# A diffusion-transformer block on one core: the key product and the second group of probability transposes change places on TensorE

## The chip, the core and the metric

The kernel runs on one core of one Trainium2 chip. The metric is device time in microseconds (us) for one execution of the whole program. Five engines run their own instruction streams and meet at semaphores: TensorE (PE in the profile; its weight loads are listed as PEld), VectorE (DVE), ScalarE (ACT), GpSimd (POOL) and SyncE (SP), which here only issues DMAs.

## The reference

One transformer block with conditioned layer norms, for x of 128 batches x 32 tokens x 128 features in float32, 16 heads of 8 features, and a feed-forward width of 512:

```python
ada = (c @ W_ada + b_ada)[:, None, :]
shift1, scale1, gate1, shift2, scale2, gate2 = jnp.split(ada, 6, axis=-1)
h = _layernorm(x) * (1.0 + scale1) + shift1
Q, K, V = ((h @ W + b).reshape(B, N, NHEAD, HEAD_DIM) for W, b in ((Wq, bq), (Wk, bk), (Wv, bv)))
scores = jnp.einsum('bqhd,bkhd->bhqk', Q, K) / np.sqrt(HEAD_DIM)
attn = jax.nn.softmax(scores, axis=-1)
attn_out = jnp.einsum('bhqk,bkhd->bqhd', attn, V).reshape(B, N, D_MODEL) @ Wo + bo
x = x + gate1 * attn_out
h = _layernorm(x) * (1.0 + scale2) + shift2
return x + gate2 * (jax.nn.gelu(h @ W1 + b1, approximate=False) @ W2 + b2)
```

## The kernel before, in words

The 4096 tokens are cut into NS = 8 tiles of 512 (16 batches each). A tile t is two pairs of 128-token groups, n = 2t and 2t+1. The order of every engine's work is written out by hand; no planner sets it. After a hand-written start, each engine runs seven rounds `attend(t)`, t = 1 to 7, and then a stage of feed-forward rounds `feed(t)`. Only the attention rounds are touched.

In one round of attention TensorE works on several tiles at once. The first half: the transposes of the probabilities of pair n-1 (L405, in two groups of four, `prob_transposes(n-1, 0)` and `(n-1, 1)`), transposes of a gated branch (L443) and of the normalized x of tile t+2 (L350), the query product of tile t+1 (L356 to L358, in round 7 an up-projection in its place), then `values(n-1)` (probabilities times values, 64 small matmuls, L419) and `scores(n+1)` (32 matmuls, L395). The second half: `prob_transposes(n, 0)`, `attn_transposes(t-1)` (L432), the value product of tile t+1 (`project_v`), `prob_transposes(n, 1)`, the key product of tile t+2 (`project_k`, rounds 1 to 5 only), `out_project(t-1)` (L437), `values(n)`, `scores(n+2)`. TensorE takes its stream in order, so an instruction whose semaphore is not there yet holds all that stands behind it.

Each of the three products is `split_product` (L353): h and the weights are split in a high and a low part in a rounded float32 format, and three matmuls of 128 x 512 (L356, L357, L358) sum w_lo h_hi, w_hi h_lo and w_hi h_hi. The second needs h_lo.

`project_k(t+2)` waits (L360 to L366) for `k_ready` (ScalarE has emptied the bank ps_k of the tile before) and for `hlo_ready`, count t+1: h_lo of tile t+2. The chain to that h_lo begins in the same round: VectorE takes the row maxima and subtracts them (`less_max(n)`, L804 and L808), adds attention into x (L849), scales the transposed x (`scale_h(t+2)`, L788); GpSimd adds the shift (`shift(t+2)`, L292); ScalarE rounds to h_hi (`high_of_h(t+2)`, L687); GpSimd subtracts to h_lo (`low_of_h(t+2)`, L296).

All probability transposes go to one bank, ps_p. ScalarE copies it to probT after each group of four (`take_probT`, L673), and the next group of transposes waits for that copy (L402). `values(n)` waits for both copies of its pair (L412).

ScalarE's second half, in order: `take_probT(n, 0)`, `take_attnT(t-1)` (L679), `take_probT(n, 1)`, `exps(n+1)` (the exponential, L667), `mask_k(t+2)` (L651, two activations that take the key product out of ps_k into kTm), and in round 1 also the rounding of the feed-forward weights (L691). SyncE then copies kTm into the masked form kexp with eight DMAs (`expand_k`, L212), behind four DMAs that place the values (`expand_v`, L223); `scores` of tile t+2 waits for kexp at the end of the next round (L386).

Of the kernel before, what the change touches and what calls it, by code (L numbers as in the profile page):

```python
# [12 lines left out]
def dit_block(nc, x, cond, W_ada, b_ada, Wq, bq, Wk, bk, Wv, bv, Wo, bo, W1, b1, W2, b2, out):  # L13
# [28 lines left out]
    with ExitStack() as ctx:  # L42
# [300 lines left out]
        def _(pe):  # L343
            def xn_transposes(u):
                pe.wait_ge(xn_ready, u)
                if u > 1:
                    pe.wait_ge(h_scaled, u - 1)
                for j in range(SB):
                    c = slice(j * P, (j + 1) * P)
                    last = nc.tensor.transpose(ps_x[:, c], xn[u % 2][:, c], ident[:, :])  # L350
                last.then_inc(xnT_ps, 1)

            def split_product(bank, weights, own, u, done):  # L353
                w_hi, w_lo = weights
                hi, lo = h_hi[u % 2][:, :], h_lo[u % 2][:, :]
                nc.tensor.matmul(bank, w_lo[:, own], hi, start=True, stop=False)  # L356
                nc.tensor.matmul(bank, w_hi[:, own], lo, start=False, stop=False)  # L357
                nc.tensor.matmul(bank, w_hi[:, own], hi, start=False, stop=True).then_inc(done, 1)  # L358

            def project_k(t):  # L360
                if t == 2:
                    pe.wait_ge(wlo_ready, 3)
                    pe.wait_ge(k0_act, 4)
                else:
                    pe.wait_ge(k_ready, t - 2)
                pe.wait_ge(hlo_ready, t - 1)  # L366
                split_product(ps_k[:, :], (wk_hi, wk_lo), slice(0, D), t, k_ps)

            def project_q(t):
                pe.wait_ge(vx_ready, t)  # L370
                split_product(ps_q[:, :], (wq_hi, wq_lo), slice(0, D), t, q_ps)

            def project_v(t):
                pe.wait_ge(q_ready, t - 1)
                split_product(ps_q[:, :], (wv_hi, wv_lo), slice(0, D), t, v_ps)

            def scores(n):
                t, p = n // 2, n // 2 % 2
                if t < 2:
                    pe.wait_ge(q_early, min(n + 1, 3))  # L380
                    pe.wait_ge(k0_act, n + 1)
                    if n == 0:
                        pe.wait_ge(k0_dve, 1)
                elif n % 2 == 0:
                    pe.wait_ge(q_ready, t - 1)
                    pe.wait_ge(kexp_in[p], kexp_count(t))  # L386
                if n:
                    pe.wait_ge(dif_ready, n)
                for j in range(2):
                    for b in range(Q4):  # L390
                        for r in range(RT):
                            q = slice((n % 2 * 2 + j) * P + b * N, (n % 2 * 2 + j) * P + (b + 1) * N)
                            rows = slice(r * RP, (r + 1) * RP)
                            o = r * T + j * HR * N
                            last = nc.tensor.matmul(ps_s[b * N:(b + 1) * N, o:o + HR * N], qT[p][rows, q],  # L395
                                                    kexp[p][rows, :, q], start=True, stop=True)
                last.then_inc(s_ps, 1)

            def prob_transposes(n, j):
                pe.wait_ge(prob_ready, n + 1)  # L400
                if n or j:
                    pe.wait_ge(probT_ready, 2 * n + j)  # L402
                for g in range(HQ):
                    o = g // 2 * T + j * HR * N + g % 2 * P
                    last = nc.tensor.transpose(ps_p[:, g * P:(g + 1) * P], prob[n % 2][:, o:o + P], ident[:, :])  # L405
                last.then_inc(probT_ps, 1)

            def values(n):
                t, p = n // 2, n // 2 % 2
                if n % 2 == 0:  # L410
                    pe.wait_ge(vexp_in[p], vexp_count(t))
                pe.wait_ge(probT_ready, 2 * n + 2)  # L412
                if n:
                    pe.wait_ge(attn_ready, n)
                for j in range(2):
                    for b in range(Q4):
                        for g in range(HQ):
                            o = j * OW + g * Q4 * VW
                            last = nc.tensor.matmul(ps_o[b * N:(b + 1) * N, o:o + Q4 * VW],  # L419
                                                    probT[n % 2][:, j, g * P + b * N:g * P + (b + 1) * N],  # L420
                                                    vexp[p][:, :, ((n % 2 * 2 + j) * Q4 + b) * HQ + g, :],
                                                    start=True, stop=True)
                last.then_inc(o_ps, 1)

            def attn_transposes(t):
                pe.wait_ge(attn_ready, 2 * t + 2)
                if t:
                    pe.wait_ge(x2_ready, t)
                else:
                    pe.wait_ge(obias_ready, 1)  # L430
                for j in range(SB):
                    last = nc.tensor.transpose(ps_b[:, j * P:(j + 1) * P], attn[t % 2][:, j, :], ident[:, :])  # L432
                last.then_inc(attnT_ps, 1)

            def out_project(t):
                pe.wait_ge(attnT_ready, t + 1)
                nc.tensor.matmul(ps_b[:, :], wo_sb[:, :], attnT[:, :], start=True, stop=True).then_inc(wo_ps, 1)  # L437

            def branch_transposes(t):
                pe.wait_ge(z_ready, t + 1)  # L440
                for j in range(SB):
                    c = slice(j * P, (j + 1) * P)
                    last = nc.tensor.transpose(ps_b[:, c], zT[:, c], ident[:, :])  # L443
                last.then_inc(zT_ps, 1)

            def up(t, c):
                if c == 0:
                    pe.wait_ge(hlo_ready, t - 1 + NS)
                if t:
                    pe.wait_ge(hid_ready, t * FC - FC + c + 1)  # L450
                split_product(ps_ff[c], (w1_hi, w1_lo), slice(c * P, (c + 1) * P), t, ff_ps)
# [90 lines left out]
            def attend(t):  # L542
                n = 2 * t
                prob_transposes(n - 1, 0)
                if t > 1:
                    branch_transposes(t - 2)
                xn_transposes(t + 2)
                prob_transposes(n - 1, 1)
                if t + 1 < NS:
                    project_q(t + 1)  # L550
                else:
                    pe.wait_ge(ff_wlo_ready, 2)
                    pe.wait_ge(k_ready, NS - 2)
                    pe.wait_ge(hlo_ready, NS - 1)
                    up(0, 0)
                values(n - 1)
                scores(n + 1)

                prob_transposes(n, 0)
                attn_transposes(t - 1)  # L560
                if t + 1 < NS:
                    project_v(t + 1)
                prob_transposes(n, 1)
                if t + 2 < NS:
                    project_k(t + 2)
                if t + 1 == NS:
                    pe.wait_ge(vx_ready, NS)
                    up(0, 1)
                out_project(t - 1)
                values(n)  # L570
                if t + 1 < NS:
                    scores(n + 2)

            for t in range(1, NS):
                attend(t)
# [486 lines left out]
```

## Time and profile before

| what | value |
|---|---|
| three timed runs | 178.67, 176.56, 178.87 us; median 178.67 |
| the profiled execution, its device time | 177.03 us |
| its span in the trace | 175.2 us |
| busy in the span: PE | 155.7 us (89%) |
| DVE | 143.7 us (82%) |
| ACT | 115.6 us (66%) |
| POOL | 96.3 us (55%) |
| mean granted TensorE clock | 0.99 of full speed |
| key products per execution at the changed place | 5 |

The span is the time from the first to the last instruction that the trace shows; the device time is 1.83 us longer. A row of the timeline reads: start, duration, engine, line, operation, output and inputs with shapes, the count of merged instructions, and in brackets how long the engine sat idle before it and what released it. The start of a matmul to the start of the next one is what it takes of TensorE's stream; the listed duration also has its pipelined tail.

### The profile page before, as it was taken

The numbers are of one execution on the slowest core, as the hardware profiler recorded it, in microseconds if no ns is written. First come the engines' busy times: TensorE is split into PE (matmuls) and PEld (weight loads), VectorE is DVE, ScalarE is ACT, GpSimd is POOL, SyncE is SP. The second block draws the span as 40 slices with busy tenths as digits, with TensorE's granted clock in tenths as the row PEclk, the third lists the DMA queues.
The fourth block names the chain that finished last, engine by engine and source line by source line (L and its number), as shares of the span: only waits on it lengthen the run. The fifth ranks groups of instructions, "written<-read, shape, count | busy, mean of one in ns | idle before, by whom it ended". The sixth has DMA issues, their size and how long they took to land.

```text
span 175.2 us, 5344 instructions
## 1 busy us (share of the span) xinstructions
PE 155.7 (89%) x2121; PEld 116.2 (66%) x2121; DVE 143.7 (82%) x325; ACT 115.6 (66%) x188; POOL 96.3 (55%) x99
## 2 busy tenths in 40 slices
PE   1488486889999999999999999999989989999992
PEld 0454255367777786867777877688758867888860
DVE  2798964799999989999999899967697839778763
ACT  2339279487858376665684644986957867988960
POOL 7339953618429856182390652893275988964100
PEclk9999997899999999999999999999999999999999
DMA  4940172036353452444615520000002202102212
GB/s 145 271 110 0 33 199 81 14 77 100 71 80 65 87 90 54 79 66 85 94 33 95 82 66 5 7 0 4 0 0 60 64 0 60 50 10 60 64 42 78
DMA packets 13286, 11.29 MB, mean 64 GB/s; under 512 B 1727, under 2 KB 11214, under 8 KB 13262
## 3 DMA queue, kind: packets, MB, share of 16 engines
q1 hardware_dynamic: 12126, 10.17, 26.8%
q10 hardware_dynamic: 1136, 0.79, 1.5%
q8 instruction: 17, 0.28, 0.7%
q14 instruction: 7, 0.06, 0.1%
HBM read 3.35 MB, written 2.10 MB: 31 GB/s over the span
## 4 chain that ended last, share of the span: by engine, by line
PE 70%; POOL 10%; DVE 6%; ACT 5%; issue 4%; DMA 2%; SPq 1%; POOLq 0%
PE ps_o L419 14%; PE ps_p L405 9%; PE ps_s L395 9%; PE ps_b L437 4%; PE ps_q L356 2%; PE ps_q L358 2%; PE ps_x L350 2%; PE ps_q L357 2%; POOL hT L292 2%; POOL xn L287 2%; ACT kexp L642 2%; PE ps_b L443 2%; PE ps_k L356 2%; POOL rstd L261 2%; PE ps_b L432 2%
## 5 line engine op out<-in xcount | busy, mean ns | idle before, releaser
L292 POOL TENSOR_TENSOR hT<-hT,adaT 128x512 f32<-128x512 f32 x15 | 18.4, 1225 | 41.1 <-DVE hT L788 41.1
L673 ACT ACTIVATE probT<-ps_p 128x512 f32<-128x512 f32 x32 | 19.2, 599 | 27.8 <-PE ps_p L405 27.8
L844 DVE TENSOR_TENSOR hid_lo<-hid,hid_hi 128x512 fp32r<-128x512 f32 x32 | 23.8, 746 | 9.7 <-ACT hid L699 9.6
L419 PEld LDWEIGHTS ps_o<-vexp,probT 128*32 128x32 f32 x1024 | 23.7, 111 | 11.5 <-issue 8.1
L419 PE MATMUL ps_o<-vexp,probT 128*32 128x36 f32 x1024 | 25.5, 200 | 2.7 <-ACT probT L673 2.7
L296 POOL TENSOR_TENSOR h_lo<-hT,h_hi 128x512 fp32r<-128x512 f32 x14 | 18.0, 1284 | 17.4 <-ACT h_hi L687 17.4
L804 DVE TENSOR_REDUCE smax<-ps_s 128x32 f32<-128x1024 f32 x16 | 19.6, 1223 | 2.5 <-PE ps_s L395 2.3
L405 PE MATMUL ps_p<-ident,prob 128*128 128x128 f32 x128 | 20.2, 280 | 0.8 <-ACT probT L673 0.7
L395 PE MATMUL ps_s<-kexp,qT 64*32 64x256 f32 x512 | 18.9, 408 | 1.7 <-DVE qT L933 1.7
L261 POOL TENSOR_TENSOR rstd<-var,minus_half 128x4 f32<-128x4 f32 (+1 forms) x17 | 17.0, 1005 | 5.8 <-DVE var L780 4.8
L405 PEld LDWEIGHTS ps_p<-ident,prob 128*128 128x128 f32 x128 | 14.1, 140 | 9.2 <-issue 7.5
L808 DVE TENSOR_TENSOR sdif<-ps_s,smax 128x1024 f32<-128x1024 f32 x16 | 19.6, 1224 | 0.6
L667 ACT ACTIVATE prob<-sdif 128x1024 f32<-128x1024 f32 x16 | 16.9, 1058 | 2.0 <-DVE sdif L808 2.0
L287 POOL TENSOR_TENSOR xn<-xn,rstd 128x512 f32<-128x512 f32 x15 | 17.1, 1141 | 1.2
L284 POOL TENSOR_TENSOR xn<-x_sb,mv 128x512 f32<-128x512 f32 x15 | 16.9, 1127 | 0.0
L768 DVE BATCH_NORM_STATS2 bn<-x_sb 128x6 f32<-128x128 f32 x64 | 14.3, 276 | 1.4 <-DMA x_sb<-in_x_dram 1.4
L687 ACT ACTIVATE h_hi<-hT 128x512 fp32r<-128x512 f32 x14 | 8.9, 638 | 8.5 <-POOL hT L292 8.4
L395 PEld LDWEIGHTS ps_s<-kexp,qT 64*32 64x32 f32 x512 | 8.2, 112 | 5.9 <-DVE qT L933 2.7
L698 ACT ACTIVATE hid_hi<-ps_s,biasT 128x512 fp32r<-128x512 f32 x16 | 11.0, 686 | 1.0 <-PE ps_s L358 0.8
L642 ACT ACTIVATE kexp<-ps_k,kbias,kmask 128x256 f32<-128x256 f32 x24 | 11.3, 607 | 0.0
L699 ACT ACTIVATE hid<-ps_s,biasT 128x512 f32<-128x512 f32 x16 | 11.0, 690 | 0.0
L788 DVE TENSOR_TENSOR hT<-ps_x,adaT 128x512 f32<-128x512 f32 x15 | 10.2, 680 | 1.0 <-PE ps_x L350 1.0
(157 smaller groups left out, 345.1 us busy)
## 6 DMA issues: line engine op xcount, KB each, us to landing
kexp<-kTm SPq DMA_DIRECT2D x48, 64.0 KB, 2.3
vexp<-vx SPq DMA_DIRECT2D x32, 72.0 KB, 2.0
x_sb<-in_x_dram SPq DMA_DIRECT2D x7, 256.0 KB, 5.2
out_dram<-x_sb SPq DMA_DIRECT2D x7, 256.0 KB, 2.3
w_sb<-in_L_cond_W_dram SPq DMA_DIRECT2D x2, 256.0 KB, 4.2
x_sb<-in_x_dram SPq DMA_DIRECT2D x2, 128.0 KB, 2.9
wada_sb<-in_L_cond_W_ada_dram ACTq DMA_DIRECT2D x1, 256.0 KB, 5.4
wada_sb<-in_L_cond_W_ada_dram ACTq DMA_DIRECT2D x1, 128.0 KB, 3.1
```

Source lines behind the costliest of these rows:

```text
L261: pool.tensor_tensor(rstd[:, c], var[:, c], minus_half[:, 0:c.stop - c.start], ALU.pow).then_inc(rstd_ready, 1)
L284: pool.tensor_tensor(xn3, x3, along_features(mv[:, c, 0]), ALU.subtract).then_inc(xn_sub, 1)
L287: pool.tensor_tensor(xn3, xn3, along_features(rstd[:, c]), ALU.mult).then_inc(xn_ready, 1)
L292: pool.tensor_tensor(h, h, ada(SHIFT2 if u >= NS else SHIFT1, u % NS), ALU.add).then_inc(h_ready, 1)
L296: pool.tensor_tensor(h_lo[u % 2][:, :], hT[u % 2][:, :], h_hi[u % 2][:, :], ALU.subtract).then_inc(hlo_ready, 1)
L395: last = nc.tensor.matmul(ps_s[b * N:(b + 1) * N, o:o + HR * N], qT[p][rows, q], kexp[p][rows, :, q], start=True, stop=True)
L405: last = nc.tensor.transpose(ps_p[:, g * P:(g + 1) * P], prob[n % 2][:, o:o + P], ident[:, :])
L419: last = nc.tensor.matmul(ps_o[b * N:(b + 1) * N, o:o + Q4 * VW], probT[n % 2][:, j, g * P + b * N:g * P + (b + 1) * N], vexp[p][:, :, ((n ...
L673: nc.scalar.activation(probT[n % 2][:, j, :], ps_p[:, :], ACT.Copy).then_inc(probT_ready, 1)
L804: nc.vector.tensor_reduce(smax[n % 2][:, :], heads, axis=AX.X, op=ALU.max).then_inc(max_ready, 1)
L808: nc.vector.tensor_tensor(pair_heads(sdif[n % 2]), heads, smax[n % 2][:, :].unsqueeze(2).to_broadcast([P, 2 * H, N]), ALU.subtract).then_i ...
L844: nc.vector.tensor_tensor(hid_lo[:, c, :], hid[:, c, :], hid_hi[:, c, :], ALU.subtract).then_inc(hid_lo_ready, 1)
```

## The change

In the second half of rounds 1 to 7 the calls `prob_transposes(n, 1)` and `project_k(t + 2)` change places in TensorE's stream. The key product (and its two waits) then stands directly behind the value product, and the second group of probability transposes behind both, directly ahead of `out_project(t - 1)`. In rounds 6 and 7 there is no key product, so their order stays as it was. No instruction is added or removed, and the streams of the other engines stay.

```diff
@@ -560,9 +560,9 @@
                 attn_transposes(t - 1)
                 if t + 1 < NS:
                     project_v(t + 1)
-                prob_transposes(n, 1)
                 if t + 2 < NS:
                     project_k(t + 2)
+                prob_transposes(n, 1)
                 if t + 1 == NS:
                     pe.wait_ge(vx_ready, NS)
                     up(0, 1)
```

## Rows read from the trace of the kernel before

**Rows 1.** The page, chain that ended last, shares of the span by engine.
```profile
PE 70%; POOL 10%; DVE 6%; ACT 5%; issue 4%; DMA 2%; SPq 1%; POOLq 0%
```

**Rows 2.** Windows, rounds 2 and 4: length, busy (instructions) per engine, clock, DMA share, GB/s.
```profile
46.81:58.57 11.76, 11.76 (x240) 8.74 (x232) 11.35 (x23) 7.40 (x11) 6.65 (x7) 1.00 0.42 75
...
70.09:81.62 11.53, 11.53 (x240) 8.71 (x232) 10.75 (x21) 7.42 (x11) 5.37 (x5) 1.00 0.42 74
```

**Rows 3.** Waits from 41 to 104 us: total, times, longest (us).
```profile
DVE smax L804 <- PE ps_s L395: 1.9, 8, 0.3
```

**Rows 4.** Timeline, TensorE, round 4, second half, from the second group of transposes.
```profile
77.00 0.60 PE L405 MATMUL ps_p<-ident,prob 128*128 128x128 f32 x4
...
77.35 0.48 PE L356 MATMUL ps_k<-h_hi,wk_lo 128*128 128x512 f32 x1
...
78.14 1.02 PE L437 MATMUL ps_b<-attnT,wo_sb 128*128 128x512 f32 x2
...
79.09 1.57 PE L419 MATMUL ps_o<-vexp,probT 128*32 128x36 f32 x64
```

**Rows 5.** Timeline, GpSimd, h_lo of rounds 1, 2 and 4.
```profile
40.67 1.28 POOL L296 TENSOR_TENSOR h_lo<-hT,h_hi 128x512 fp32r<-128x512 f32 x1 [0.74 <-ACT h_hi L687]
...
52.89 1.29 POOL L296 TENSOR_TENSOR h_lo<-hT,h_hi 128x512 fp32r<-128x512 f32 x1 [0.74 <-ACT h_hi L687]
...
75.82 1.28 POOL L296 TENSOR_TENSOR h_lo<-hT,h_hi 128x512 fp32r<-128x512 f32 x1 [0.74 <-ACT h_hi L687]
```

**Rows 6.** Timeline, TensorE, the same place in rounds 1 and 2.
```profile
42.19 0.60 PE L405 MATMUL ps_p<-ident,prob 128*128 128x128 f32 x4
...
53.72 0.60 PE L405 MATMUL ps_p<-ident,prob 128*128 128x128 f32 x4
54.32 0.47 PE L356 MATMUL ps_k<-h_hi,wk_lo 128*128 128x512 f32 x1
...
56.04 1.57 PE L419 MATMUL ps_o<-vexp,probT 128*32 128x36 f32 x64
```

**Rows 7.** Timeline, TensorE, round 6, without a key product: transposes, out-projection, values.
```profile
100.06 0.60 PE L405 MATMUL ps_p<-ident,prob 128*128 128x128 f32 x4
100.49 1.02 PE L437 MATMUL ps_b<-attnT,wo_sb 128*128 128x512 f32 x2
101.45 1.58 PE L419 MATMUL ps_o<-vexp,probT 128*32 128x36 f32 x64
```

**Rows 8.** Timeline, TensorE, a split product directly behind another one, and what follows it.
```profile
120.96 0.40 PE L356 MATMUL ps_k<-h_hi,w_lo 128*128 128x512 f32 x1
...
121.66 0.60 PE L432 MATMUL ps_b<-ident,attn 128*128 128x128 f32 x4
```

**Rows 9.** Timeline from 142.5 us, a split product that waits for h_lo.
```profile
142.80 1.26 POOL L296 TENSOR_TENSOR h_lo<-hT,h_hi 128x512 fp32r<-128x512 f32 x1 [0.74 <-ACT h_hi L687]
...
144.11 0.19 PEld L356 LDWEIGHTS ps_k<-h_hi,w_lo 128*128 128x128 f32 x1 [1.00 <-POOL h_lo L296]
144.12 0.50 PE L356 MATMUL ps_k<-h_hi,w_lo 128*128 128x512 f32 x1 [0.76 <-POOL h_lo L296]
```

**Rows 10.** Timeline, ScalarE, the end of round 1, and rounds 4 to 5.
```profile
45.66 1.14 ACT L691 ACTIVATE w_hi<-w_sb 128x512 fp32r<-128x512 f32 x2
47.51 0.60 ACT L673 ACTIVATE probT<-ps_p 128x512 f32<-128x512 f32 x1 [0.70 <-PE ps_p L405]
...
77.64 0.60 ACT L673 ACTIVATE probT<-ps_p 128x512 f32<-128x512 f32 x1 [0.49 <-PE ps_p L405]
...
79.08 1.44 ACT L651 ACTIVATE kTm<-ps_k,kbias,kmask 128x512 f32<-128x512 f32 x2
82.31 0.60 ACT L673 ACTIVATE probT<-ps_p 128x512 f32<-128x512 f32 x1 [1.80 <-PE ps_p L405]
```

**Rows 11.** Timeline, SyncE's issues of kexp in round 4, and the scores that need them.
```profile
81.19 6.72 SPq L212 DMA_DIRECT2D kexp<-kTm  x8
...
92.12 1.09 PE L395 MATMUL ps_s<-kexp,qT 64*32 64x256 f32 x32
```

**Rows 12.** Windows of two microseconds around the one fall of the clock.
```profile
28.00:30.00 2.00, 2.00 (x75) 1.72 (x77) 0.36 (x1) 2.00 (x5) 0.89 (x1) 0.66 0.04 9
30.00:32.00 2.00, 2.00 (x33) 0.90 (x18) 1.90 (x10) 2.00 (x5) 2.00 (x3) 0.50 0.00 0
...
36.00:38.00 2.00, 1.42 (x10) 0.98 (x11) 1.97 (x2) 1.85 (x4) 0.00 (x0) 1.00 0.35 82
```

## Prediction

> **What bounds the kernel now.** I read the chain of waits first: 70% of the span's last-ending chain is TensorE [rows 1]. The question is then whether TensorE has any slack in the stage that is changed, so I cut that stage into rounds with the windows view. Round 4 takes 11.53 us and TensorE is busy for 11.53 of them; round 2 takes 11.76 and is as full [rows 2]. VectorE, the next candidate, is busy 10.75 us of round 4, and in the list of waits it is VectorE that waits for TensorE's scores, 8 times, 1.9 us in all [rows 3]. So from round 3 on TensorE's stream sets the pace, and whatever is inserted into that stream is paid in full. The timeline of the second half is what the sum is read from: in round 4 the second group of transposes starts at 77.00, the key product at 77.35, the out-projection at 78.14, the values at 79.09 [rows 4].
>
> **What moves.** TensorE's stream is in order, so the key product brings its two waits to the earlier place and holds everything behind it, the transposes included. The wait for the emptied bank ps_k is long met: ScalarE empties it a round earlier. The wait for h_lo is not. In round 4 h_lo is finished at 75.82 + 1.28 = 77.10 [rows 5], and the key product would now like to start where the transposes started, at 77.00 [rows 4]. In rounds 3 and 5 the distances are the same to 0.02 us. In round 2 h_lo ends at 52.89 + 1.29 = 54.18 and the slot is at 53.72; there the key product already waited before, since it began 0.60 behind the transposes (54.32) and not 0.35 as in round 4 [rows 5, 6]. In round 1 h_lo ends at 41.95 and the slot is at 42.19: no wait [rows 5, 6].
>
> **What a release costs.** Two rows bound the time from the end of h_lo to the first matmul that waited for it: 0.14 in round 2 (54.18 to 54.32) [rows 5, 6], and 0.06 late in the kernel (144.06 to 144.12) [rows 9]. I take 0.14, from the same product in the same stage. The key product then starts at 54.32 in round 2, a wait of 0.60 (low end 0.52); in round 4 at 77.24, a wait of 0.24 (low end 0.16); likewise in rounds 3 and 5.
>
> **What the changed neighbours cost.** Without any wait the swap is neutral. Before, from the transposes to the values: 0.35 + 0.79 + 0.95 = 2.09 [rows 4]. After: a split product directly behind another one takes 0.70 (120.96 to 121.66) [rows 8], and transposes with the out-projection behind them take 1.39 to the values (100.06 to 101.45) [rows 7]: 0.70 + 1.39 = 2.09. In a round with a wait the product does not follow directly, and takes what it took behind the transposes, 0.77 in round 2 and 0.79 in round 4 (low end 0.70). That is why a waiting round pays some 0.08 on top of its wait.
>
> The rounds: round 1, 0. Round 2: 0.60 + 0.77 + 1.39 = 2.76 against 56.04 - 53.72 = 2.32 before [rows 6], so +0.44. Rounds 3, 4, 5: 0.24 + 0.78 + 1.39 = 2.41 against 2.09, +0.32 each. **Sum: 0.44 + 3 x 0.32 = +1.40 us.** With both low ends (release 0.06, no loss of adjacency) it is 0.29 + 3 x 0.16 = +0.77. For the high end I let each of the four waiting products lose one whole weight load more, 0.19 [rows 9]: +2.16.
>
> In the waiting row the weight load starts at 144.11 and its matmul 0.01 later [rows 9], so the load costs hardly anything after a wait. The Trainium skill (TensorE: Matmul & The Clock Gate, Part 2, Step-by-step) says that loads are hidden because TensorE pulls them ahead of matmuls in flight. By that rule alone a product held by a semaphore loses this cover and should pay its load; the sum would be +2.16. The trace sides with the lower value.
>
> **Does the round give it back?** I expect not. The chain that makes h_lo starts from the scores at the end of the round before, so it moves with TensorE: a wait of 0.24 in one round shifts the h_lo of the next by as much, and does not shrink or grow. VectorE waits for TensorE at the start of the half-rounds [rows 3], so it cannot pull ahead. The later stage hangs on the values of the last round and shifts as a whole.
>
> **What gets late elsewhere, and why I cost it at nothing.** The second copy of probabilities on ScalarE comes 1.02 later by the clock (pT at 78.02 and not 77.00), 0.70 later against TensorE's own shift of 0.32. Is the copy still in time for the values? It starts 0.64 behind the first transpose and lasts 0.60 [rows 4, 10], so it is over 1.24 after it; TensorE wants the values 1.39 after it [rows 7]. Cover 0.15, none of it lost. Behind the copy on ScalarE stand the exponential and the two activations that empty ps_k; they slip by the same 0.70. ScalarE has 1.80 idle before the next copy [rows 10], so 1.1 remains. Round 1 is tighter: the weight rounding ends at 46.80, becomes 47.50, and the next copy wants to start at 47.51 [rows 10]. That cover is gone to the hundredth, and I cost it at 0 to 0.05. On SyncE the eight kexp issues start at 81.19; they may now start when ScalarE is done, 79.08 + 1.44 + 1.02 = 81.54, 0.03 later than before after taking off the shift. They end near 88.3, the scores need them at 92.44 (92.12 shifted) [rows 11]: 4 us of cover. Value placement, GpSimd and VectorE see no change in order.
>
> **From the sum to a time.** The profiled execution took 177.03 us for a span of 175.2; with +1.40 it would be 178.4. Its time lies 1.64 below the median of the three runs (178.67), and these spread from 176.56 to 178.87. The four executions together centre on 177.8, and I put the forecast there: 177.8 + 1.4 = **179.2 us**. A measurement of this kernel can tell about 2%, 3.6 us, from no change; 1.4 us (0.8%) is inside it.
>
> **The rivals.**
> *A. No stall: the time does not move (177.8).* If the granting of the wait overlaps the value product's last matmul, or h_lo comes 0.1 to 0.2 earlier by chance of the run, rounds 3 to 5 are neutral as worked out above, and only round 2 pays its 0.2 to 0.4. For it: the missed margin is only 0.10 (77.10 against 77.00). Against it: four rounds repeat it to 0.02 us. Chance 0.12.
> *B. Slower by over 2%: the ScalarE queue becomes the bound.* Place: the exponential and ps_k's emptying sit behind the later copy. If the slip of 0.70 exceeds the idle time, the next round's first copy, the transposes that wait for its bank and the query product come late. It decides from a slip of 1.80 [rows 10]; for 2% each of the five rounds must lose 0.71, a slip of 2.5. With that price the time is 177.8 + 1.4 + 5 x 0.4 = 181.2 at a slip of 2.2, and 182.7 at 2.5. For it: round 1 has no cover left. Against it: in rounds 2 to 5 it needs three times the slip I find. Chance 0.04.
> *C. Slower by the clock.* The one fall of the granted clock, to 0.66 and 0.50 over 28 to 32 us (half is its lower level, 1.2 GHz), cost about 2 x 0.34 + 2 x 0.50 = 1.7 us [rows 12]. If the new waits brought one such fall per round, 5 x 1.7 + 1.4 gives 187.7; with one fall in all, 180.9. Against it: from 36 to 38 us TensorE was busy 1.42 of 2.00 and the clock stayed at 1.00 [rows 12]; the changed rounds stay busy for over 95%. The Trainium skill (TensorE: Matmul & The Clock Gate, A second HAM failure mode) reports a kernel whose frequent short pauses between groups of matmuls made the clock swing; by that rule this change would be a loss of several us. Chance 0.03.
> *D. A gain.* The bank ps_k is filled earlier, which could free ScalarE or SyncE sooner; but ScalarE empties it behind the exponential, which now comes later. If the low ends of all neighbour costs held and no wait came, 177.8 - 0.4 = 177.4. Chance 0.04.
>
> **How the numbers follow.** The forecast has 0.77, A 0.12, B 0.04, C 0.03, D 0.04. The forecast's own range is +0.8 to +2.2 on a base between 176.6 and 178.9, which gives 177.4 to 181.1; A and D lie at 177.4 to 178.2 and are mostly in it. I give 177.2 to 181.0. Faster by over 2% needs something that no row supports: 0.02. Slower by over 2%: B's and C's stronger halves and the spread of the runs, 0.06. Within 2%: 0.92.
>
> **What would show each step.** In the profile after: the key product at 0.06 to 0.14 behind the end of h_lo in rounds 2 to 5, with idle time on the weight load put down to GpSimd's h_lo, and none in round 1; round length 11.85 in rounds 3 to 5 (11.53 before) and about 12.2 in round 2; the distance from the second transposes to the values 1.39 in all rounds; ScalarE idle about 1.1 before the next round's first copy. The forecast is wrong if rounds 3 to 5 stay at 11.53 (A), if the transposes of a round's start wait for ScalarE (B), if the clock column shows less than 1.00 behind 40 us (C), or if the later stages take up the shift.

## The result and the profile after

Over 22 runs each the changed kernel has a median of 179.26 us (177.63 to 180.56) and the kernel before one of 177.71 us (175.06 to 179.82): +1.55 us. The ratio is 1.013, with a 95% interval of 1.0098 to 1.0163. (It counts only runs within 1.5% of the fastest of their own kernel, which leaves out 12 of the 22 before and one of the 22 after, so it lies above the ratio of all medians, 1.009.) A second set of runs of the same kernel, below, gave 1.007 (1.003 to 1.011). So the change makes the kernel slower by about 1%, inside the 2% that count as the same.

The page of the changed kernel, busy time and the chain that ended last, beside [rows 1]:

```profile
PE 157.6 (88%) x2121; PEld 117.2 (66%) x2121; DVE 143.8 (81%) x325; ACT 115.3 (65%) x188; POOL 96.3 (54%) x99
...
PE 69%; POOL 10%; DVE 7%; ACT 5%; issue 5%; DMA 2%; SPq 1%; POOLq 0%; ACTq 0%
```

The picture is unchanged: TensorE is still the chain. The difference shows only when the stage is cut into rounds. Windows, rounds 2 and 4, beside [rows 2]:

```profile
48.82:60.67 11.85, 11.77 (x240) 8.63 (x232) 10.77 (x22) 8.06 (x13) 7.09 (x7) 1.00 0.42 76
72.50:84.35 11.85, 11.77 (x240) 8.63 (x232) 10.83 (x21) 7.42 (x11) 5.36 (x5) 1.00 0.43 77
```

Round 4 takes 11.85 and not 11.53 us; rounds 3 and 5 take 11.83 and 11.84. TensorE is now idle for 0.08 of rounds 2 and 4. Round 2 takes 11.85 where it took 11.76, and round 6, without a key product, 10.83 to 10.84 in both kernels. The timeline of round 4, all engines, shows the place, beside [rows 4, 5]:

```profile
78.22 1.28 POOL L296 TENSOR_TENSOR h_lo<-hT,h_hi 128x512 fp32r<-128x512 f32 x1 [0.74 <-ACT h_hi L687]
...
79.18 0.40 PE L358 MATMUL ps_q<-h_hi,wv_hi 128*128 128x512 f32 x1
...
79.62 0.19 PEld L356 LDWEIGHTS ps_k<-h_hi,wk_lo 128*128 128x128 f32 x1 [0.49 <-issue]
79.65 0.47 PE L356 MATMUL ps_k<-h_hi,wk_lo 128*128 128x512 f32 x1
...
80.43 0.60 PE L405 MATMUL ps_p<-ident,prob 128*128 128x128 f32 x4
...
80.86 1.02 PE L437 MATMUL ps_b<-attnT,wo_sb 128*128 128x512 f32 x2
...
81.82 1.58 PE L419 MATMUL ps_o<-vexp,probT 128*32 128x36 f32 x64
```

The value product's last matmul starts at 79.18 and frees its slot 0.23 later (the spacing of matmuls of this shape in an unheld stream), at 79.41. The key product starts at 79.65: 0.24 late, 0.15 behind the end of h_lo (78.22 + 1.28 = 79.50). Transposes to values take 81.82 - 80.43 = 1.39, as in [rows 7].

Reading the list of waits takes care here. From 41 to 106 us it has these lines, of which the second answers to [rows 3]:

```profile
DVE smax L804 <- PE ps_s L395: 2.8, 10, 0.3
PEld ps_k L356 <- issue: 1.9, 4, 0.5
```

The wait is there, four times and 1.9 us in all on the weight load, but its releaser is called "issue", not GpSimd. The matmul row has no bracket at all, since the pipelined tail of the product before (0.40 long where its slot is 0.23) covers most of the gap. One who looked for idle time of PE by GpSimd would have found nothing. The distance from the end of h_lo to the next start is what gives it away.

ScalarE, timeline of round 4 to 5, beside [rows 10]:

```profile
81.06 0.60 ACT L673 ACTIVATE probT<-ps_p 128x512 f32<-128x512 f32 x1 [1.50 <-PE ps_p L405]
...
82.50 1.44 ACT L651 ACTIVATE kTm<-ps_k,kbias,kmask 128x512 f32<-128x512 f32 x2
85.04 0.60 ACT L673 ACTIVATE probT<-ps_p 128x512 f32<-128x512 f32 x1 [1.10 <-PE ps_p L405]
```

Its idle time before the next copy has gone from 1.80 to 1.10.

**Where the 3.1 us between the two spans come from.** The span went from 175.2 to 178.3, but 2.10 of that lie ahead of the changed place: the first transposes of the attention output start at 43.08 and not at 40.98. From there to the same transposes in round 6 it is 101.96 - 43.08 = 58.88 against 98.92 - 40.98 = 57.94: the change costs 0.94 in this trace. The windows show what differs in the start stage. The granted clock of the kernel before fell once [rows 12]; that of the changed kernel fell twice:

```profile
22.00:24.00 2.00, 2.00 (x6) 0.99 (x5) 0.00 (x0) 0.00 (x0) 1.28 (x1) 0.50 0.56 144
...
36.00:38.00 2.00, 2.00 (x10) 1.73 (x8) 1.93 (x8) 0.42 (x1) 0.00 (x0) 0.50 0.50 115
```

Both kernels have the same instructions there, and the traces below show falls at other times or none. So they belong to the run, not to the code. How much of the 2.10 they make is argued, not isolated: a_late_hlo and b_late_hlo, with no fall, reach the same transposes at 40.63 and 40.37; a_act1, with only the first of the two falls (20 to 26 us), at 42.11; the changed kernel, with both, at 43.08. They can also account for a good part of the spread of some 3 us among runs of one kernel: of the twelve runs of a_again the four with a mean clock of 1.00 took 177.36 to 178.13 us, the eight below it 178.30 to 179.75.

### The profile page after: what moved, and what is told of

Its sections match the earlier page's. It is cut to its first block, busy times and chain, and to the rows that moved or that the text cites. A ratio compares the mean times of both kernels' runs of the same rounds, so it can differ in the third digit from the quotient of the medians.

```text
span 178.3 us, 5344 instructions
## 1 busy us (share of the span) xinstructions
PE 157.6 (88%) x2121; PEld 117.2 (66%) x2121; DVE 143.8 (81%) x325; ACT 115.3 (65%) x188; POOL 96.3 (54%) x99
## 4 chain that ended last, share of the span: by engine, by line
PE 69%; POOL 10%; DVE 7%; ACT 5%; issue 5%; DMA 2%; SPq 1%; POOLq 0%; ACTq 0%
PE ps_o L419 14%; PE ps_p L405 10%; PE ps_s L395 7%; PE ps_b L437 4%; PE ps_k L356 3%; PE ps_q L358 2%; PE ps_q L356 2%; PE ps_x L350 2%; PE ps_q L357 2%; POOL hT L292 2%; POOL xn L287 2%; ACT kexp L642 2%; PE ps_b L443 2%; POOL rstd L261 2%; DMA bias_rows<-in_L_cond_bv_dram 2%
## 5 line engine op out<-in xcount | busy, mean ns | idle before, releaser
L405 PE MATMUL ps_p<-ident,prob 128*128 128x128 f32 x128 | 21.1, 290 | 0.5 <-ACT probT L673 0.3
L405 PEld LDWEIGHTS ps_p<-ident,prob 128*128 128x128 f32 x128 | 14.9, 146 | 9.7 <-issue 8.1
L395 PE MATMUL ps_s<-kexp,qT 64*32 64x256 f32 x512 | 17.6, 384 | 1.7 <-DVE qT L933 1.7
```

## The experiments

The theory: TensorE's stream is full; the key product now arrives ahead of h_lo and waits for it with everything behind it. The rivals: the slip on ScalarE costs the time, or the new neighbours on TensorE do. The lengths of rounds below run from the attention transposes (L432) of one round to those of the next, or from first transposes to first transposes; both agree to 0.02 us where nothing else is said. The kernels traced in a single execution (a_late_hlo 178.65 us, b_late_hlo 176.70, a_act1 180.00, a_act3 180.15, a_split_values 177.12) are read by their rounds and not by their times. Where a kernel has added lines, the line numbers in its rows are shifted by a few.

**1. The wait taken away, the order kept (a_low_last).**

```diff
-                pe.wait_ge(hlo_ready, t - 1)
-                split_product(ps_k[:, :], (wk_hi, wk_lo), slice(0, D), t, k_ps)
+                pe.wait_ge(hhi_ready, t - 1)
+                hi, lo = h_hi[t % 2][:, :], h_lo[t % 2][:, :]
+                nc.tensor.matmul(ps_k[:, :], wk_lo[:, :], hi, start=True, stop=False)
+                nc.tensor.matmul(ps_k[:, :], wk_hi[:, :], hi, start=False, stop=False)
+                pe.wait_ge(hlo_ready, t - 1)
+                nc.tensor.matmul(ps_k[:, :], wk_hi[:, :], lo, start=False, stop=True).then_inc(k_ps, 1)
```

> The kernel after, with the three matmuls of the key product reordered: the two that need only h_hi first, the wait for h_lo only ahead of the third. Theory (the wait for h_lo is the whole cost): h_lo comes 0.24 behind the value product's end, the third matmul is due 0.46 behind it, so the wait is hidden; rounds 3 to 5 go from 11.84 back to 11.53 us, round 2 to 11.6 or less, and the time to within 0.3 us of the kernel before. Rival (the slip on ScalarE, or the new neighbours on TensorE, cost the time): the order of the streams is still the new one, so rounds 3 to 5 stay at 11.8 and the time about 1.3 us above the kernel before.

Measured: 177.78 us, ratio 1.0015 (0.9983 to 1.0048). Windows, round 4:

```profile
71.01:82.52 11.51, 11.51 (x239) 8.71 (x232) 10.74 (x22) 7.43 (x11) 5.36 (x5) 1.00 0.42 75
```

Rounds 3 to 5 are at 11.51 to 11.52, even 0.01 to 0.02 under the kernel before, with the new order and the new timing of ScalarE. In round 2 (11.70, where I had expected 11.6 or less) h_lo came at 55.18 and the third matmul, due at 54.93 + 0.23 = 55.16, still waited a little:

```profile
54.71 0.39 PE L368 MATMUL ps_k<-h_hi,wk_lo 128*128 128x512 f32 x1
...
55.24 0.50 PE L371 MATMUL ps_k<-h_lo,wk_hi 128*128 128x512 f32 x1
```

It is the wait for h_lo, then, and neither rival: both their causes are still in this kernel.

**2. The same edit in the kernel before (b_low_last).** The diff is the same, on the old order.

> The kernel before, with the same reordered key product. Theory: rounds 3 to 5 had no wait in the kernel before, so they stay at 11.53 us; where round 2 waited 0.25 for h_lo, that wait goes (round 2 at 11.53 instead of 11.76), and the time moves by at most -0.3 us, not to be told from none. Rival (reordering the three matmuls is itself a gain, by changed neighbours or weight loads): rounds 3 to 5 fall below 11.53.

Measured: 177.30 us against 177.71, ratio 0.9975 (0.9937 to 1.0013), not to be told from none. Rounds 3 to 5 stay at 11.53, round 2 takes 11.53 to 11.54 where the kernel before had 11.76. Reordering the three matmuls gains nothing by itself; it only hides a wait where there is one.

**3. More wait, in both orders (a_late_hlo, b_late_hlo).**

```diff
                 shift(t + 2)
+                if t >= 3:
+                    rstd_units(t + 5)
                 low_of_h(t + 2)
                 if t < 3:
                     rstd_units(*((3,), (4, 5), (6, 7))[t])
-                else:
-                    rstd_units(t + 5)
```

> The kernel after, with GpSimd's reciprocal root of the same round put ahead of h_lo from round 3 on, so h_lo comes one such operation (about 1.0 us) later. Theory: the wait is fully exposed, so rounds 3 to 5 grow by the whole 1.0 us, from 11.84 to about 12.8. Rival (the wait is only partly exposed or TensorE is held by something else): they grow by clearly less than 0.8.

> The kernel before, with the same operation of about 1.0 us ahead of h_lo from round 3 on. Theory: the key product's slot is 0.35 later here, which leaves 0.11 to 0.2 of slack behind h_lo, so rounds 3 to 5 grow by about 0.8 (to 12.35), some 0.45 less in total length than the kernel after with the same delay. Rival (h_lo is not what holds the key product): rounds 3 to 5 stay at 11.53.

Measured, rounds 3 to 5: 12.04 to 12.06 in the new order (+0.21), 11.62 to 11.63 in the old one (+0.10). Both expectations missed, and the dose was the reason: GpSimd used to stand idle for 0.74 between the shift and h_lo, and most of the added 1.0 fits in there. Round 4 of the new order, then of the old:

```profile
76.66 1.28 POOL L296 TENSOR_TENSOR h_lo<-hT,h_hi 128x512 fp32r<-128x512 f32 x1
...
78.09 0.47 PE L356 MATMUL ps_k<-h_hi,wk_lo 128*128 128x512 f32 x1 [0.28 <-POOL h_lo L296]
```

```profile
75.55 1.29 POOL L296 TENSOR_TENSOR h_lo<-hT,h_hi 128x512 fp32r<-128x512 f32 x1
...
76.99 0.47 PE L356 MATMUL ps_k<-h_hi,wk_lo 128*128 128x512 f32 x1
```

With a wait of 0.45 the matmul's row does name GpSimd's h_lo: the gap is now longer than the tail of the product before. Counted from the half-round's first transposes (76.01 here, 77.78 in the changed kernel), h_lo starts 0.65 and not 0.44 behind: 0.21 later, and the round grows by 0.21. In the old order the same 0.21 costs 0.10, so the old order had 0.11 of slack, as [rows 4, 5] give (77.35 against 77.10 + 0.14). With this measured dose, worked out afterwards, the theory's arithmetic holds on both sides. The growth of less than 0.8 that was the rival's number in the new order came from the dose, not from a wait that was only partly exposed.

**4. The changed kernel once more (a_again).** No edit.

> The kernel after once more, unchanged, for the size of the change with a second set of runs and a second trace. Theory: its rounds 3 to 5 take 11.84 us again, and round 2 takes 11.85 if TensorE comes to the second half of round 1 as late as in the first trace (42.6 us) and 12.2 if it comes there at about 40 us; the median lies 1.1 to 1.6 us above the kernel before. Rival (part of the first difference was the start stage of the one trace and not the change): the median lies less than 0.7 above it.

Measured: 178.88 us against 177.95, ratio 1.007 (1.003 to 1.011). The medians lie 0.93 apart, below the 1.1 to 1.6 that I expected and above the rival's 0.7. Rounds 3 to 5 take 11.85 to 11.86. Round 2 takes 12.05, though TensorE came to the second half of round 1 at 40.3, for which I had stated 12.2; and round 1 takes 11.77 where the kernel before had 11.60. From round 1 to round 6 it is 59.38 us, 1.44 above the kernel before. Rounds 1 and 2 together take 23.82, against 23.36 before (11.60 + 11.76). Three other traces have the new order and unchanged code in these two rounds, and there the sum is 23.83 (a_late_hlo), 23.79 (a_act1) and 23.81 (a_act3); only the first trace of the changed kernel has 23.36 (11.51 + 11.85). Round 1 had been costed at no wait; timeline:

```profile
40.56 1.28 POOL L296 TENSOR_TENSOR h_lo<-hT,h_hi 128x512 fp32r<-128x512 f32 x1 [0.74 <-ACT h_hi L687]
...
41.81 0.40 PE L358 MATMUL ps_q<-h_hi,wv_hi 128*128 128x512 f32 x1
...
41.95 0.19 PEld L356 LDWEIGHTS ps_k<-h_hi,wk_lo 128*128 128x128 f32 x1 [0.18 <-issue]
...
42.24 0.39 PE L356 MATMUL ps_k<-h_hi,wk_lo 128*128 128x512 f32 x1
```

h_lo ends at 41.84 and the slot is at 41.81 + 0.23 = 42.04, so it is in time by 0.20, and still the product starts 0.20 late. In back-to-back matmuls that nothing holds, a weight load can start with the matmul before it, 0.23 ahead of its own (the next two loads here do). This one started 0.14 after that point, and its matmul 0.29 behind the load. That is no fixed price. The same place in a_late_hlo, with h_lo 0.22 ahead of the slot:

```profile
41.60 0.40 PE L358 MATMUL ps_q<-h_hi,wv_hi 128*128 128x512 f32 x1
41.72 0.19 PEld L356 LDWEIGHTS ps_k<-h_hi,wk_lo 128*128 128x128 f32 x1 [0.16 <-issue]
...
41.84 0.40 PE L356 MATMUL ps_k<-h_hi,wk_lo 128*128 128x512 f32 x1
```

Here the load is 0.12 behind the same point and the matmul starts on time. In a_act3 (h_lo 0.21 ahead, load 0.14 behind) it is on time too, and in a_act1 (0.23 ahead, load 0.12 behind) it is 0.18 late. What decides between the two outcomes the traces do not show.

**5. Load on ScalarE (a_act1, a_act3).**

```diff
                 if t + 2 < NS:
                     mask_k(t + 2)
+                if t >= 3:
+                    for i in range(3):
+                        nc.scalar.activation(spare[:, i * T:(i + 1) * T], w1_sb[:, :], ACT.Copy)
```

(a_act1 has one activation.)

> The kernel after with one more activation of 128 x 512 (0.6 us) on ScalarE behind the emptying of ps_k, from round 3 on. Theory: ScalarE has 1.10 us idle there after the change, so nothing moves: rounds 3 to 5 stay at 11.84. Rival (the slip on ScalarE is what the change costs, its queue is at its limit): rounds 3 to 5 grow by up to 0.5 each.

> The kernel after with three such activations (about 1.7 us) from round 3 on. Theory: 1.10 of them are covered by ScalarE's idle time, the rest, 0.5 to 0.7, delays the next round's first copy and reaches TensorE: rounds 4 and 5 and the ones behind them without a key product show it as far as ScalarE's cover goes, so rounds 4 and 5 take 12.3 to 12.5 us. Rival (the copies have more slack than the idle time shows): they stay below 12.0.

ScalarE in round 4 to 5 of a_act1, and in round 3 to 4 of a_act3:

```profile
83.30 0.63 ACT L743 ACTIVATE spare<-w_sb 128x512 f32<-128x512 f32 x1
84.51 0.60 ACT L674 ACTIVATE probT<-ps_p 128x512 f32<-128x512 f32 x1 [0.58 <-PE ps_p L406]
```

```profile
70.05 1.67 ACT L743 ACTIVATE spare<-w_sb 128x512 f32<-128x512 f32 x3
71.61 0.59 ACT L674 ACTIVATE probT<-ps_p 128x512 f32<-128x512 f32 x1
```

With one activation rounds 3 to 5 stay at 11.84 to 11.85. ScalarE has room: its idle time before the next copy has only shrunk, from 1.10 to 0.58. So rival B is out. (The whole run took 180.0 us; the same extra work also stands in rounds 6 and 7, ahead of the first gelu.) With three, ScalarE is late for the copy and the first halves grow by 0.35 (scores to scores 5.63, was 5.28). I expected 12.3 to 12.5 in rounds 4 and 5. From first transposes to first transposes they took 11.87 and 11.89, below the 12.0 that the rival had named. Its reason, more slack in the copies, is not the one: the second halves had become shorter, 6.25 instead of 6.56, because the wait for h_lo was gone. In round 6, which has no such wait, the round grew by 0.34 (11.17, was 10.83). A delay in the first half and the wait for h_lo do not add up.

**6. The opposite: a shorter first half (a_split_values).**

```diff
-                pe.wait_ge(probT_ready, 2 * n + 2)
+                pe.wait_ge(probT_ready, 2 * n + 1)
                 if n:
                     pe.wait_ge(attn_ready, n)
                 for j in range(2):
+                    if j:
+                        pe.wait_ge(probT_ready, 2 * n + 2)
```

> The kernel after, with values() split: its first 32 matmuls wait only for the first copy of probabilities, the second copy is waited for ahead of the last 32. That takes some 0.15 us of waiting out of the first half of each round. Theory (the chain to h_lo hangs on the scores at the round's start and on VectorE, not on TensorE's position in the first half): the key product's slot comes 0.15 earlier, h_lo does not, the wait grows by what the first half gained, and rounds 3 to 5 stay within 0.05 of 11.84; rounds 6 and 7 without a key product shrink by 0.1 to 0.15 (10.83 to about 10.70). Rival (h_lo moves with TensorE): rounds 3 to 5 shrink by the same 0.1 to 0.15.

Rounds 3 to 5: 11.84. Round 6 without a key product: 10.77 (was 10.83). The first halves became shorter by 0.06 (5.22, was 5.28; in round 7 as well), and in rounds 3 to 5 the wait took it back. Timeline of round 4:

```profile
75.44 1.29 POOL L296 TENSOR_TENSOR h_lo<-hT,h_hi 128x512 fp32r<-128x512 f32 x1 [0.74 <-ACT h_hi L689]
...
76.88 0.47 PE L356 MATMUL ps_k<-h_hi,wk_lo 128*128 128x512 f32 x1
```

The value product's last matmul started at 76.33, so the slot was at 76.56 and the wait 0.32, against 0.24. The theory's number for rounds 3 to 5 holds; the gain of 0.1 to 0.15 that I gave for rounds 6 and 7 was 0.06.

**7. Two versions meant to be faster (c_first_half, b_split_values).** c_first_half is b_low_last with the query product ahead of the second transposes of the first half:

```diff
                 prob_transposes(n - 1, 0)
-                if t > 1:
-                    branch_transposes(t - 2)
-                xn_transposes(t + 2)
-                prob_transposes(n - 1, 1)
                 if t + 1 < NS:
                     project_q(t + 1)
...
+                prob_transposes(n - 1, 1)
+                if t > 1:
+                    branch_transposes(t - 2)
+                xn_transposes(t + 2)
                 values(n - 1)
```

> A version that may beat both: the kernel before with the key product reordered as in b_low_last, and in the first half of a round the query product put ahead of prob_transposes(n-1, 1), the transposes of the gated branch and of x behind them. Theory: the same rule, that TensorE's stream is full and only its waits can be taken out. Two waits of the first half go: some 0.07 for the first copy of probabilities and 0.15 for the second, so a round takes 11.35 to 11.45 us, in six rounds 0.6 to 1.0 us; total 0.5 to 1.3 us below the kernel before. Rival (the later transposes of x delay h_lo and VectorE): rounds of 11.6 or more, and a time above the kernel before.

Measured: 178.11 us against 177.95, ratio 1.0026 (0.9992 to 1.0061), rounds of 11.64 to 11.65 (round 1 11.70): the expectation failed, and the rival's 11.6 or more came. Timeline, first half of round 4:

```profile
70.59 0.66 PE L409 MATMUL ps_p<-ident,prob 128*128 128x128 f32 x4
...
71.29 0.60 ACT L677 ACTIVATE probT<-ps_p 128x512 f32<-128x512 f32 x1 [1.80 <-PE ps_p L409]
...
72.03 0.63 PE L409 MATMUL ps_p<-ident,prob 128*128 128x128 f32 x4
...
73.46 1.58 PE L423 MATMUL ps_o<-vexp,probT 128*32 128x36 f32 x64
```

From the first to the second transposes it is 1.44, exactly as in the kernel before: that distance is set by the one bank ps_p and its copy, whatever TensorE does in it. Behind the second transposes there was now more work than the copy needs (1.43 to the values, where the old order took 1.31). The rival's reason, a late h_lo, is not the cause: h_lo ends 7.01 behind the round's first transposes (77.60), as in the kernel before, and its matmul starts at 78.53.

b_split_values is b_low_last with values() split as in 6.

> The candidate for a version that beats both: the kernel before, with the key product reordered as in b_low_last and values() split as in a_split_values. Theory: with the h_lo wait hidden, the 0.15 us of the first half is a gain in every round: 11.53 to about 11.40, in seven rounds 0.7 to 1.0 us, on top of the 0.2 of b_low_last; total 0.5 to 1.5 us below the kernel before. Rival (TensorE has no such wait, its pipelined matmuls only look as if they did; or the mid-stream wait costs as much): rounds stay at 11.5.

Measured: 176.73 us against 178.05, ratio 0.9939 (0.9904 to 0.9973). All rounds from 1 to 5 take 11.45 to 11.47. It is faster than the kernel before by 0.3 to 1.0%, and so than the changed one, which is slower than that. The steady round gained 0.07 and not 0.13. By the rounds the sum is 0.14 in round 1 (from 11.60), 0.30 in round 2 (from 11.76), 3 x 0.07 in rounds 3 to 5 and 0.07 in round 6: 0.7 us, inside the interval's 0.5 to 1.7 and at the low end of the expected 0.5 to 1.5 (the medians lie 1.3 apart).

## Why the prediction was right, and where it was not

The forecast was 179.2 us, +1.4 on a base of 177.8. The medians are 179.26 on 177.71. That the two agree to 0.1 us is in part luck: the difference of the medians is 1.55 here and 0.93 in the second set. By its steps:

- *TensorE's stream sets the pace and an insertion is paid in full*: shown for the wait at this place in rounds 3 to 5. It is the whole cost (experiment 1), and added waiting was paid one to one (3). It does not hold for any insertion anywhere in the round: see the step on the chain, below.
- *Rounds 3 to 5, +0.32 each (release 0.14)*: measured +0.31 to +0.33, release 0.15. The swap without a wait was called neutral; with the reordered product it is 0.01 to 0.02 per round better (1).
- *ScalarE slips by 0.70 and keeps 1.1 idle*: 1.10; one more activation changed nothing (5). *Transposes to values 1.39*: 1.39. *Round 1's weight rounding on ScalarE ends just in time, 0 to 0.05*: in a_again the next copy starts 0.70 behind its transposes (47.54 - 46.84), as before. *The clock stays at 1.00 in the rounds*: it did, so rival C did not come. The clock that swings with short pauses, of which the Trainium skill reports (TensorE: Matmul & The Clock Gate, A second HAM failure mode), was not seen here, where TensorE stays busy for 11.77 of 11.85 us.
- *Round 2, +0.44, a round of about 12.2*: missed as a fixed number. The step that failed is the reading that h_lo of round 2 is late by the kernel's nature. Counted from the round's first transposes h_lo ends 7.00 to 7.01 later in the steady rounds. In round 2 it was 7.37 in the kernel before, 7.00 in the trace of the changed kernel, 7.22 in a_again and 7.39 in a_late_hlo, and the round took 11.85, 12.05 and 12.23 in these three. It is VectorE that is behind there, and by the same amounts. These are its first row maxima of round 2, in the kernel before, the changed kernel and a_again:

```profile
47.35 1.22 DVE L804 TENSOR_REDUCE smax<-ps_s 128x32 f32<-128x1024 f32 x1
...
49.00 1.22 DVE L804 TENSOR_REDUCE smax<-ps_s 128x32 f32<-128x1024 f32 x1
...
47.24 1.21 DVE L804 TENSOR_REDUCE smax<-ps_s 128x32 f32<-128x1024 f32 x1
```

  They start 0.54, 0.18 and 0.40 behind the round's first transposes (46.81, 48.82, 46.84), 0.56 in a_late_hlo, and 0.18 in every steady round. In the changed kernel's trace VectorE had caught up in round 1, where it idles 0.41 and 0.28 for TensorE (from 41.26 and 42.48); in the other three it does not wait there. What lets it catch up in one trace and not in another is open. That TensorE came late out of the start stage is not enough: in a_low_last it came to the attention transposes of round 1 at 41.97 and h_lo was still at 7.39, in b_split_values at 41.46 and h_lo was at 7.00.
- *Round 1, no wait*: missed in a_again (+0.17) and a_act1 (+0.16). The comparison of h_lo's end with the matmul's slot was too coarse: with h_lo 0.20 to 0.23 ahead of the slot the load was issued 0.12 to 0.14 later than in an unheld stream, and of four traces two lost 0.18 to 0.20 by it and two nothing (4). The prediction weighed a statement of the Trainium skill (TensorE: Matmul & The Clock Gate, Part 2, Step-by-step) that loads are pulled ahead of matmuls in flight. The traces agree with it where nothing is held: loads in back-to-back matmuls start up to 0.23 ahead of their own. In rounds 3 to 5 the array had already run dry and the load started 0.03 ahead of its matmul, so there the higher sum that the prediction drew from it was wrong. In the two traces where round 1 lost time, the loss has the size of a load (0.19).
- *The chain moves with TensorE, a wait neither shrinks nor grows*: true for the wait itself, but too general. The chain is tied to the scores at the start of the round and runs over VectorE; TensorE's own position in the first half does not enter. So a delay of 0.35 there swallowed the wait (5), and a gain of 0.06 to 0.07 was taken back by it (6).
- *How it would show*: I wrote that idle time would be put down to GpSimd's h_lo. The list calls it "issue".

Over rounds 1 to 5 the change costs 0.94 us in one trace and 1.44 in the other, for a forecast of 1.40. In the second the agreement is in the sum: rounds 1 and 2 together cost 0.46, forecast 0.44, but 0.17 of it fell in round 1. In the first trace they cost nothing together (-0.09 and +0.09), which is nearly the whole gap to the forecast. In nine of the twelve traces, of both orders, h_lo of round 2 starts 12.21 to 12.22 behind h_lo of round 1, whatever TensorE did between them; only where VectorE had to wait for scores in round 1 (the changed kernel, a_split_values, b_split_values) is it 12.37 to 12.96. So in the nine VectorE sets the time of that h_lo, and the two rounds of the new order come to the same sum however it is divided; no run isolated this.

## What to carry to other kernels

On an engine that takes its stream in order, a step may be moved up only as far as its latest operand allows. Compare the operand's end with the new slot before the order is changed, and leave the weight load room: h_lo 0.20 to 0.23 ahead of the slot was on time in two of four traces only. Where an operand is late by less than the step lasts, issue the parts of the step that do not need it first: here that hid the wait of 0.24 us and gave back 0.33 per round. And a gain ahead of such a wait is worth nothing until the wait itself is hidden: the same split of values() gave nothing in rounds 3 to 5 of one kernel (6) and 0.07 us per round in the other (7).

## What the runs showed of the hardware that was not expected

- A weight load that was issued 0.12 to 0.14 us behind the point at which it would have been issued in an unheld stream, with the array still busy, cost 0.18 to 0.20 in a_again and a_act1 and nothing in a_late_hlo and a_act3. With the array idle the same load came 0.03 ahead of its matmul.
- The granted clock falls in the start stage at different times in runs of the same code. In the kernel before it is 28 to 32 us [rows 12], after TensorE had been busy for 0.29 of the 2 us from 26 to 28; in the changed kernel 20 to 26 and 34 to 38; in a_late_hlo, where TensorE was busy for 0.06 of the 2 us from 26 to 28, it stayed at 1.00. First the kernel before, then a_late_hlo:

```profile
26.00:28.00 2.00, 0.29 (x12) 0.32 (x13) 1.44 (x9) 2.00 (x5) 0.18 (x1) 1.00 0.63 192
...
20.00:24.00 4.00, 2.54 (x11) 1.49 (x12) 1.94 (x3) 0.94 (x2) 3.36 (x3) 1.00 0.48 119
24.00:28.00 4.00, 1.71 (x17) 1.55 (x16) 3.63 (x15) 4.00 (x10) 1.05 (x1) 1.00 0.77 219
28.00:32.00 4.00, 3.67 (x99) 2.29 (x99) 2.38 (x11) 4.00 (x9) 2.67 (x3) 1.00 0.02 4
```

  The attention transposes of round 1 began at 40.37 and 40.63 in the two traces with no fall, at 40.27 to 42.11 in the eight with one (the kernel before: 40.98), and at 41.46 and 43.08 in the two with two. So the place and length of a fall count as well as the number. A single span therefore says little about a change of 1 us; the length of the steady rounds, which repeats to 0.02 us, says it at once.
